# A fused attention and expert layer: head pairs in two laps of 512 queries, 112 early pairs of maxima banks

## The edit

A head pair is handled in two laps of 512 queries each, instead of one pass over 1,024. A lap goes over all 32 key blocks in 8 rounds of four key blocks; the sums of its even and its odd key blocks are kept apart in the four quarters of the PSUM bank (before: two heads by two halves of the queries). Maxima are negated, transposed and moved per lap. The sums are copied out and moved per lap, to two tiles for even and odd, which are added before the quotients. Of the output, the projection of the first 512 queries is made before the last sums are there. The expert stage holds 112 pairs of banks instead of 140, the attention stage 800 banks instead of 744. The pattern with six maxima a round is gone.

```diff
-EARLY_SUPERS = 2
 PAIRS = OT * BANKS
-MORE_PAIRS = 12
+LAP_PAIRS = PAIRS // 2
+EARLY_PAIRS = 112
...
-LATER_BANKS = (SUPERS - EARLY_SUPERS) * SUPER_BANKS - MORE_BANKS
-SIX, SEVEN, SLOW_ROUNDS = "svsmmssmsvsmmssm", "smmssmsvsmmssmvms", 26
+LAP_BANKS = SUPER_BANKS // 2
+EARLY_BANKS = 2 * EARLY_PAIRS
+LATER_BANKS = SUPERS * SUPER_BANKS - EARLY_BANKS
+LAP_ROUNDS = ROUNDS // 2
+SEVEN, WIDE = "smmssmsvsmmssmvms", "ssssvssssv"
 def pattern(r):
-    return SIX if r < SLOW_ROUNDS else SEVEN if r < WIDE_FROM else WIDE
+    return SEVEN if r < WIDE_FROM else WIDE
...
+def wait_maxima_moved(engine, c, lap):
+
+    engine.wait_ge(c.max_rows_in[lap % 2], (lap // 2 + 1) * ROW_MOVES * DMA)
...
-                    if n == PAIRS - 1:
-                        dve.wait_ge(pair_read, PAIRS)
-                        for step in negate_maxima(nc, c, 0):
+                    if (n + 1) % LAP_PAIRS == 0:
+                        dve.wait_ge(pair_read, n + 1)
+                        for step in negate_maxima(nc, c, n // LAP_PAIRS):
                             step()
...
+        def key_block(r, part, odd):
+
+            return (r % LAP_ROUNDS * 2 + part) * 2 + odd
...
-                kb, grp, j = slot_of(s * ROUNDS + r, i)
-                r0, k0 = GROUP * grp, (2 * r + kb) * P
+                part, grp, odd = slot_of(s * ROUNDS + r, i)
+                r0, k0, j = GROUP * grp, key_block(r, part, odd) * P, r // LAP_ROUNDS
                 nc.tensor.matmul(bank_of("s", x), c.kr[s % SLOTS][r0:r0 + GROUP, k0:k0 + P], c.qr[s % SLOTS][r0:r0 + GROUP, j * GT:(j + 1) * GT],
                                  start=True, stop=True).then_inc(st_full, 1)
...
+                    for odd in range(2):
+                        q = 2 * grp + odd
+                        last = nc.tensor.matmul(pv[VC * q:VC * (q + 1), :], values_and_one(2 * s + grp, key_block(r, part, odd)),
+                                                pr[:, rounds % 2 * SPR + place(rounds, part, grp, odd), :],
+                                                start=first, stop=final, skip_group_check=True)
+                last.then_inc(pv_done, 1)
...
-                    if s and r == 1:
-                        keep_sums(s - 1)
+                    if rounds > LAP_ROUNDS and rounds % LAP_ROUNDS == 1:
+                        keep_sums(rounds // LAP_ROUNDS - 1)
...
+            pe.wait_ge(early_split, 2)
+            project(0, 0)
+            project(0, 1).then_inc(o_full, 1)
+            times_v(SUPERS - 1, ROUNDS - 1, 0)
             project_early(1)
-
-            pe.wait_ge(sums_ready, SUPERS)
+            times_v(SUPERS - 1, ROUNDS - 1, 1)
+            project(1, 1).then_inc(o_full, 1)
...
-            for i in range(OT // 2):
-                if i % 2 == 0:
-
-                    pe.wait_ge(a_low, i // 2 + 1)
+            pe.wait_ge(a_low, 1)
+            for i in (2, 3):
                 project(i, 1).then_inc(o_full, 1)
```

More of the change, by code:

```diff
@@ L51 @@
 LINKS = 4
+LAPS = 2 * SUPERS
+LT = OT // 2
 ROW_MOVES = 2 * P // 32
@@ L145, in turn @@
-        nc.vector.wait_ge(c.max_chain, LINKS * s + 3)
-        nc.vector.transpose(c.turned[:, :], c.nmp[:, :, :, :].rearrange("p g h t -> p (g h t)").bitcast(F32)).then_inc(c.max_chain, 1)
+        if lap >= 2:
+            wait_maxima_moved(nc.vector, c, lap - 2)
+        if lap == 0:
+            nc.vector.wait_ge(c.parts_cleared, 1)
+        nc.vector.wait_ge(c.max_chain, LINKS * lap + 3)
+        nc.vector.transpose(c.turned[j][:, :], c.nmp[:, :, :, :, :].rearrange("p j g h t -> p (j g h t)").bitcast(F32)).then_inc(c.max_chain, 1)
@@ L148, in negate_maxima, with move_maxima @@
     return negated, high_part, low_part, turn
-def move_maxima(nc, c, s):
-    nc.sync.wait_ge(c.max_chain, (s + 1) * LINKS)
+def move_maxima(nc, c, lap):
+    s, j = divmod(lap, 2)
+    nc.sync.wait_ge(c.max_chain, (lap + 1) * LINKS)
     for grp in range(2):
         r0 = GROUP * grp + TOP
-        to = c.qr[s % SLOTS][r0:r0 + 2, :].bitcast(F32).rearrange("r (t b q) -> r t b q", b=P // 32, q=32)
+        to = c.qr[s % SLOTS][r0:r0 + 2, j * GT:(j + 1) * GT].bitcast(F32).rearrange("r (t b q) -> r t b q", b=P // 32, q=32)
@@ L336, in pair_at @@
         def pair_at(step, place):
-            n, total, pairs = (step - FIRST_STEP) * 2 * PLACES + place, (STEPS - FIRST_STEP) * 2 * PLACES, EARLY_SUPERS * PAIRS + MORE_PAIRS
+            n, total, pairs = (step - FIRST_STEP) * 2 * PLACES + place, (STEPS - FIRST_STEP) * 2 * PLACES, EARLY_PAIRS
             if 0 <= n < total and (n + 1) * pairs // total > n * pairs // total:
@@ L410, in _ @@
                 load_raw(m)
-            move_maxima(nc, c, 0)
+            for lap in range(2):
+                move_maxima(nc, c, lap)
         @block.tensor
@@ L1008 @@
 SUPER_BANKS = 2 * OT * BANKS
-MORE_BANKS = 2 * MORE_PAIRS
-LATER_BANKS = (SUPERS - EARLY_SUPERS) * SUPER_BANKS - MORE_BANKS
-SIX, SEVEN, SLOW_ROUNDS = "svsmmssmsvsmmssm", "smmssmsvsmmssmvms", 26
+LAP_BANKS = SUPER_BANKS // 2
[3 more added lines that the diff above has]
+SEVEN, WIDE = "smmssmsvsmmssmvms", "ssssvssssv"
 def pattern(r):
-    return SIX if r < SLOW_ROUNDS else SEVEN if r < WIDE_FROM else WIDE
+    return SEVEN if r < WIDE_FROM else WIDE
 def maxima_before(r):
-    slow = min(r, SLOW_ROUNDS)
-    return min(slow * SIX.count("m") + (r - slow) * SEVEN.count("m"), LATER_BANKS)
-WIDE = "ssssvssssv"
+    return min(r * SEVEN.count("m"), LATER_BANKS)
 WIDE_FROM = next(r for r in range(SUPERS * ROUNDS) if maxima_before(r) == LATER_BANKS)
@@ L1052, in attention_phase @@
         oT = [sb(f"oT{i}", [P, GT], F32) for i in range(2)]
-        attn = sb("attn", [P, KC, QN], F32)
-        den = sb("den", [P, KC, QN], F32)
+        attn, den = ([sb(f"{n}{i}", [P, KC, QN], F32) for i in range(2)] for n in ("attn", "den"))
         aT = [sb(f"aT{hl}", [P, KC, QN], F32R) for hl in range(2)]
-        inverse = sb("inverse", [P, GT // P, 2, 2], F32)
-        quotient, cleared = sb("quotient", [P, GT // P, 2, P], F32), sem("quotient_cleared")
+        inverse = sb("inverse", [P, GT // P, 2], F32)
+        quotient, cleared = sb("quotient", [P, GT // P, P], F32), sem("quotient_cleared")
+        both = sb("both", [P, 2, VC], F32)
         pv = c.psum[:, RING * GT:(RING + 1) * GT]
@@ L1094, in attention_phase @@
         tokens_bank = late_bank(OT // 2)
-        back_banks = [late_bank(OT // 2 + 1 + j) for j in range(2)]
+        back_bank = late_bank(OT // 2 + 1)
         def values_and_one(head, kb):
@@ L1100, in values_and_one, with place @@
             return c.v[:, first:first + VC]
-        def first_half(r, kb):
-            return maxima_before(r) + (kb if r < SLOW_ROUNDS else 0)
         def slot_of(r, i):
[L1108 to L1114, removed]
+            part, rest = divmod(i, SPR // 2)
+            odd, turn = divmod(rest, 2)
+            return part, (turn + maxima_before(r)) % 2, odd
+        def place(r, part, grp, odd):
+            return part * (SPR // 2) + odd * 2 + (grp + maxima_before(r)) % 2
+        def key_block(r, part, odd):
+            return (r % LAP_ROUNDS * 2 + part) * 2 + odd
         def maximum_of(n):
-            s, own = divmod(n + MORE_BANKS, SUPER_BANKS)
+            s, own = divmod(n + EARLY_BANKS, SUPER_BANKS)
             idx, grp = divmod(own, 2)
-            return EARLY_SUPERS + s, grp, idx // BANKS, idx % BANKS
+            return s, grp, idx // BANKS, idx % BANKS
         def maxima_in(rounds):
@@ L1130, in over_rows, with move_sums @@
                 return tile[row:row + 1, :].unsqueeze(1).broadcast_to([1, HD, GT])
-            def move_sums(s):
-                sp.wait_ge(sums_ready, s + 1)
+            def move_sums(lap):
+                s, j = divmod(lap, 2)
+                cols = slice(j * GT, (j + 1) * GT)
+                sp.wait_ge(sums_ready, lap + 1)
                 for grp in range(2):
                     k, p0 = divmod((2 * s + grp) * HD, P)
[L1137 to L1144, removed]
+                    for odd in range(2):
+                        r0 = VC * (2 * grp + odd)
+                        sp.dma_start(attn[odd][p0:p0 + HD, k, cols], oT[j][r0:r0 + HD, :]).then_inc(sums_moved[j], DMA)
+                        sp.dma_start(den[odd][p0:p0 + HD, k, cols], over_rows(oT[j], r0 + HD)).then_inc(sums_moved[j], DMA)
+            for lap in range(LAPS):
+                s, j = divmod(lap, 2)
+                if lap:
+                    if j == 0 and s + 2 < SUPERS:
                         sp.wait_ge(st_full, s * ROUNDS * SPR)
@@ L1147, in _ @@
                         load_keys(nc, c, s + 2, 1)
[L1148 to L1153, removed]
+                    move_sums(lap - 1)
+                    if lap + 1 < LAPS:
+                        move_maxima(nc, c, lap + 1)
+                if j == 1 and s + SLOTS < SUPERS:
+                    sp.wait_ge(st_full, (s * ROUNDS + ROUNDS * 3 // 4) * SPR)
                     load_keys(nc, c, s + SLOTS, 0)
@@ L1173, in max_bank @@
                 to, grp, t, b = maximum_of(n)
```

(149 more changed lines are left out.)

24 lines of the change are left out of this document (11 added, 13 removed).

## The computation

```python
x = hidden                                  # (2, 4096, 256) float32
xn = layernorm(x)
# attention, 16 heads of 16
q, k, v = (xn @ W.T + b for the three weights, split into heads)
probs = softmax(q * 16 ** -0.5 @ k.T)       # over 4096 keys
attn = (probs @ v) @ Wo.T + bo
# 8 experts, every token through every expert
h = silu(xn @ Wg[e]) * (xn @ Wu[e])
ffn = sum_e weights[:, e] * (h @ Wd[e])     # weights: routing by a sigmoid, two fall-back experts
out = x + attn + ffn
```

## The kernel as it stood

| what | value |
|---|---|
| time, median of 3 runs | 854.96 us (852.95 to 864.72) |
| time of the profiled execution | 855.15 us |
| its span on the slowest core | 853.4 us |
| TensorE busy | 821.5 us, 96% |
| VectorE busy | 722.6 us, 85% |
| ScalarE busy | 665.9 us, 78% |
| GpSimd busy | 177.0 us, 21% |
| chain of work that ended last | TensorE 40%, VectorE 26% |
| first and last maximum in the expert stage | 99.3 and 261.2 us |
| first and last maximum in the attention stage | 272.0 and 771.5 us |

### Its profile

One profiled execution on the slowest core, in us unless ns is written; L12 is line 12 of the kernel. 1 busy time (PEld: TensorE's weight loads), 2 busy tenths in 40 slices (PEclk: granted clock), 3 DMA queues, 4 the chain that ended last, 5 costly groups with the idle time before them and its releaser, 6 DMA issues.

```text
span 853.4 us, 15698 instructions; the slowest of 8 cores (846.1 to 853.4 us)
## 1 busy us (share of the span) xinstructions
PE 821.5 (96%) x6106; PEld 433.5 (51%) x6106; DVE 722.6 (85%) x1140; ACT 665.9 (78%) x1239; POOL 177.0 (21%) x147
## 2 busy tenths in 40 slices
PE   6899999999998999999999999999999999998997
PEld 4898888878886444343333333333333333332224
DVE  4876899999996888889999999999999999992802
ACT  3874545545545999998989898898889989989994
POOL 3841668878873000000000000000000000000000
PEclk8999999999998999999999999999999999999999
DMA  8587893110000020320402122040221001000001
GB/s 235 167 237 220 139 199 90 38 36 4 2 2 1 2 38 15 56 38 2 68 2 38 40 30 38 2 69 1 38 48 22 1 2 14 2 1 10 5 1 50
DMA packets 27650, 42.73 MB, mean 50 GB/s; under 512 B 6772, under 2 KB 19188, under 8 KB 26000
## 3 DMA queue, kind: packets, MB, share of 16 engines
q1 hardware_dynamic: 26200, 41.58, 23.1%
q10 hardware_dynamic: 1376, 0.14, 0.2%
HBM read 27.54 MB, written 11.57 MB: 46 GB/s over the span
## 4 chain that ended last, share of the span: by engine, by line
PE 40%; DVE 26%; issue 1%; SPq 1%; ACT 0%; DMA 0%; DVEq 0%; ACTq 0%
DVE mx L1311 25%; PE banks L1212 20%; PE banks L1195 12%; PE banks L1180 7%; PE banks L1238 1%; SPq L159 1%; DMA qr<-turned 0%; ACT pr L1296 0%; ACT oT L1281 0%; DVE nm L130 0%; DVE aT L1366 0%; DVE base L1370 0%; ACT aT L1304 0%; PE banks L1262 0%; DVE quotient L1359 0%
## 5 line engine op out<-in xcount | busy, mean ns | idle before, releaser
L1311 DVE TENSOR_REDUCE mx<-banks 128x1 f32<-128x512 f32 x744 | 465.0, 684 | 34.4 <-PE banks L1180 33.9
L1296 ACT ACTIVATE pr<-banks 128x512 f32<-128x512 f32 x880 | 454.6, 605 | 46.3 <-PE banks L1195 43.0
L1195 PE MATMUL banks<-qr,kr 64*128 64x512 f32 x1024 | 318.2, 438 | 1.9 <-DVE mx L1311 0.9
L1212 PE MATMUL banks<-pr,v 128*32 128x512 f32 x2048 | 272.7, 605 | 2.4 <-ACT oT L1281 2.4
L1180 PE MATMUL banks<-kr,qr 62*128 62x512 f32 x744 | 255.5, 437 | 7.2 <-DVE mx L1311 0.7
L1195 PEld LDWEIGHTS banks<-qr,kr 64*128 64x128 f32 x1024 | 158.9, 184 | 168.5 <-ACT pr L1296 115.1
L1180 PEld LDWEIGHTS banks<-kr,qr 62*128 62x128 f32 x744 | 120.1, 184 | 113.2 <-ACT pr L1296 69.2
L978 DVE TENSOR_REDUCE mx<-banks 128x2 f32<-128x1024 f32 x140 | 160.4, 1218 | 2.9 <-PE banks L511 2.9
L478 PE MATMUL banks<-xT,experts 64*128 64x512 f32 x768 | 137.5, 393 | 0.7 <-issue 0.7
L478 PEld LDWEIGHTS banks<-xT,experts 64*128 64x128 f32 x768 | 97.2, 186 | 8.3 <-issue 0.9
L490 PE MATMUL banks<-experts,part 64*128 64x256 f32 x768 | 86.9, 287 | 2.6 <-issue 2.6
(11 more groups left out here) (120 smaller groups left out, 405.8 us busy)
## 6 DMA issues: line engine op xcount, KB each, us to landing
kr<-k_parts_d SPq DMA_DIRECT2D x96, 128.0 KB, 5.2
k_parts_d<-part SPq DMA_DIRECT2D x16, 512.0 KB, 4.9
x_place<-in_x SPq DMA_DIRECT2D x8, 512.0 KB, 6.9
qr<-q_parts_d SPq DMA_DIRECT2D x48, 64.0 KB, 2.3
raw<-in_L_ffn_Wg SPq DMA_DIRECT2D x8, 256.0 KB, 6.7
raw<-in_L_ffn_Wu SPq DMA_DIRECT2D x8, 256.0 KB, 6.1
raw<-in_L_ffn_Wd SPq DMA_DIRECT2D x8, 256.0 KB, 6.1
q_parts_d<-part SPq DMA_DIRECT2D x4, 512.0 KB, 5.3
```

Source lines behind the costliest of these rows:

```text
L1195: nc.tensor.matmul(bank_of("s", x), c.kr[s % SLOTS][r0:r0 + GROUP, k0:k0 + P], c.qr[s % SLOTS][r0:r0 + GROUP, j * GT:(j + 1) * GT], start= ...
L1212: last = nc.tensor.matmul(pv[VC * q:VC * (q + 1), c0:c1], values_and_one(2 * s + grp, 2 * r + kb), pr[:, (s * ROUNDS + r) % 2 * SPR + plac ...
L1296: nc.scalar.activation(pr[:, x % PROBS, :], bank_of("s", x), ACT.Exp).then_inc(st_read, 1)
L1311: nc.vector.reduce_max(c.mx[to % 2][:, grp, t, b:b + 1], bank_of("m", n), AX.X).then_inc(sc_read, 1)
```

## Expected

The prediction took VectorE's maxima to bound both stages. Expert stage -18, attention rounds +11, chains +4, copies of sums +1, end -4 gave -6 us, so 849 us, range 837 to 859.

## Timing with the edit

The kernel now needs 1.3% more time.

The changed kernel takes 865.2 us (median of 4 runs, 862.8 to 867.0) against 854.7 us before (median of 4). It is slower by 10.5 us. In some executions, whatever the kernel, the cores of a die or of both show a lower granted clock and the time is some per cent longer; ratios, and the times of the experiments, are of executions without that. The ratio is 1.0133, 95% interval 1.0101 to 1.0166.

The account below looks back on a forecast made before the run.

Parts of the forecast that it names:

- What bounds the two stages: Expert and attention stages: both set by VectorE's maxima, without a pause in the first, 94.5% busy at seven maxima a round.
- The expert stage, put at -18 us: Expert stage: 112 pairs instead of 140 shorten each of 14 steps by 1.35 us, -18 of a possible -32 us.
- 10.1 was put: Expert stage: estimated step time in us after the change, against 11.45 before and 9.2 by VectorE alone.
- the reason given for a step above VectorE's own 9.2 us: Expert stage: GpSimd's operations need 9.7 us a step, and its chain through ScalarE and TensorE leaves some waiting.
- The attention stage, put at +12 us in sum: Attention stage to the end: 56 banks return, more small chains and copies, less work at the end; +11 +4 +1 -4.
- +11 for the rounds: Attention stage: 115 rounds with seven maxima and 13 wide, 573 us, against 562 us before.
- +4 for the chains: Attention stage: seven more chains ahead of the transposed maxima, four small instructions each at about 0.2 us, +4 us.
- +1 for the copies of sums: Attention stage: eight more copies of sums on ScalarE, +1 us.
- -4 at the end: After the last sums: TensorE's 24 projection matmuls become 12 and VectorE's 1.44 us of last quotients halve, -4 us.
- +16: Attention stage: rounds +11, small maxima chains +4 and ScalarE's copies of sums +1 us, without the saving at the end.
- seven more: Additional chains of small instructions ahead of the transposed maxima, costed at +4 us where VectorE is the limit.
- The strongest way to a slower kernel: Expert stage: GpSimd's chain already sets the step, so only 3 us is given back: 864 us; slower by over 2% 0.05.

## Afterwards

### Why the prediction was wrong

A chain, in what follows, is the row of four small VectorE instructions that negate the maxima of a lap, copy their high part, subtract to get the low part, and transpose them. Early maxima are those computed in the expert stage.

**What bounds the two stages**, VectorE's maxima by the prediction, was read rightly for the old expert stage, where VectorE had no idle time. In the attention stage VectorE is 94 to 95% busy in rounds with seven maxima, as put, but TensorE is 98% busy there, and in the profile's chain of work that ended last each has 33%.

**The expert stage, put at -18 us**, is the step that failed. From its first to its last early maximum the slowest core took 157.6 us instead of 161.9, -4.3. What was missing is a term for the chains that the laps bring into this stage: three, at pairs 32, 64 and 96, where the old kernel had one. The prediction counted its new chains with the attention stage and priced all four instructions at about 0.2 us, from the transposition. The old kernel's own chain in the expert stage already had a subtraction of 1.2 us, and its copy was short as it met a gap of GpSimd. In the changed kernel GpSimd works there in rows of four operations and more, and the small copy waits behind them, 0.8 us in the good case and up to 4.5 in the bad.

The rest of that step came out near, in part by luck. With the chains' copy and subtraction written as one-input reductions the stage takes 143.4 us, about 18 less than before, 10.4 us a step (the first two of its chains, four steps apart, begin at 140.30 and 181.75 us) where 10.1 was put. But the reason given for a step above VectorE's own 9.2 us, GpSimd's 9.7 us of operations and its waiting for other engines, doesn't hold: GpSimd's 39 us of 50 in the old kernel are 8.9 us a step of 11.45, not 9.7, and in that run it is busy 121.3 of 140 us. TensorE is busy in all 140, and VectorE's 9.5 us of idle time ahead of its maxima all end with TensorE. TensorE set the new step.

**The main cause of the slower time** is that wait of the copy and what hangs on it. VectorE, held for about 5 us, frees no score bank; TensorE stands for 3.7 to 4.0 us and then goes on at 1.2 GHz for some microseconds. A blocked chain costs 5.6 to 6.8 us of its core's time, one that gets through 1.7. In the profiled execution it happened 9 times in 24 and on different numbers of chains from core to core, and the slowest core sets the time. With only the chains' small instructions changed, and the laps and the 112 early pairs kept, the kernel took 849.5 us instead of 865.2: 15.7 us. That is 0.9953 (0.9936 to 0.9971) of the kernel before, and near the 849 us forecast for a kernel in which this term is nought. With a hold of 4.2 us put on VectorE behind each chain so written, a hold that doesn't come from GpSimd, the stage took 160.3 to 162.1 us again on every core and the clock fell again; with holds of 1.8 us it took 148.6 and the clock stayed at its upper level.

The Trainium skill, page "SBUF — State Buffer", section "SBUF: two separate sides", says that VectorE and GpSimd share one pair of ports as an exclusive lock, for VectorE operations in a two-port mode or with two inputs in SBUF (the latter only against a GpSimd operation that reads SBUF), and that whichever starts first has it for the whole instruction while the other waits. The trace agrees as to who waits: the copy and the subtraction (two inputs) wait, 0.8 to 4.5 and 1.2 us, the one-input reductions in their place never do (0.16 to 0.22 us); in what mode the copy ran no run shows. It differs in how long, and there the measurement decides: in bad cases the copy didn't get in at the end of the operation that it met, but only behind three or four of them. The Trainium skill, page "TensorE: Matmul & The Clock Gate", section "Part 1: The HAM clock gate", says that TensorE's clock has a lower state to which it falls back for lack of activity; the granted 0.50 after a stand of 3.94 us, and 1.00 after one of 1.30, agree.

**The attention stage, put at +12 us in sum** (+11 for the rounds, +4 for the chains, +1 for the copies of sums, -4 at the end), measured +12.5: 593.9 us from its first maximum to the end against 581.4. That the sum fits is luck, as two parts were off against each other. From its first maximum to the last exponential it took 580.9 us (848.1 - 267.2) against 567.6, +13.3 where +16 was put; from the last exponential to the end 13.0 us against 13.8, -0.8 where -4 was put. Which of the three terms in the +16 was too large stays open; of the "seven more" chains six lie in this stage (13 against 7) and two more in the expert stage.

The end of the exponentials on the slowest core after, from ScalarE's and TensorE's timelines, and ScalarE's copy of the last sums before:

```profile
833.15 14.92 ACT L1319 ACTIVATE pr<-banks 128x1024 f32<-128x1024 f32 x16
851.45 0.60 ACT L1302 ACTIVATE oT<-banks 128x512 f32<-128x512 f32 x1 [3.38 <-PE banks L1229]
...
849.42 0.97 PE L1256 MATMUL banks<-woT,aT 128*128 128x256 f32 x6
850.32 1.06 PE L1229 MATMUL banks<-pr,v 128*32 128x512 f32 x8
```

```profile
841.24 0.60 ACT L1281 ACTIVATE oT<-banks 128x512 f32<-128x512 f32 x1 [1.63 <-PE banks L1212]
```

833.15 + 14.92 = 848.1 is the end of the last exponential after. The copy of the last sums follows 3.4 us later, against 1.6 before, since the last products with the values come between, and among them matmuls of the projection that was moved ahead. From that copy to the end it took 861.1 - 851.45 = 9.7 us against 853.4 - 841.24 = 12.2. So 2.5 us were gained behind the copy, and 1.8 lost ahead of it.

**The strongest way to a slower kernel** that was named, GpSimd's row of operations setting the step of the expert stage (864 us), gave nearly the measured number by luck. GpSimd didn't set the step: with the waits gone the step fell to 10.4 us, and TensorE was busy throughout. What did the harm is VectorE's wait behind GpSimd's operations.

### What to carry to other kernels

When small bookkeeping instructions of VectorE move into a stage where GpSimd works on SBUF, don't price them by their durations in a stage where GpSimd is idle: here 0.16 us became 4.5. Look at what stands behind them in VectorE's order; if TensorE waits for it, the price is the hold, and after stands like those of 3.7 to 4.0 us here also the clock. A one-input reduction did the work of such a copy and of such a subtraction without waiting (0.16 and 0.17 us on all eight cores). And one core says little when the cost falls by chance on some of them: look at all cores.

### What the hardware showed that was not expected

The small copy was passed over at up to three boundaries between GpSimd operations (4.5 us behind operations of 1.25 us each), while in 15 of 24 chains it got in at the first (0.8 us), with the same operations in GpSimd's queue. What decides it stays open. Each of the 33 stands of TensorE of 3.65 to 3.95 us behind a chain (9 in the changed kernel, 24 with the long holds) was followed by a stretch at a granted clock of 0.50, and none of the 39 stands of 1.2 to 1.4 us was (15 in the changed kernel, 24 with the short holds). No run here has such a stand of a length in between.
